# Second attention: values by one product per 32 tokens, repeated tokens and a head mask on GpSimd

## The chip, the cores and the metric

The kernel runs on one core of one Trainium2 chip. The metric is the time of one execution in microseconds (us). All data are float32, but for the warm-up and mask operands, which are bfloat16.

## What is computed

x is 8 images of 32 channels and 16 x 16 pixels. The first layer is an attention over the 256 pixels of an image with 32 channels, followed by a group norm; its result is taken as 256 tokens of 32 channels per image. Then comes the second attention, in windows of 16 tokens with four heads of 8 channels:

```python
qkv = layer_norm(t) @ w_qkv.T                  # windows of 16 tokens, 4 heads of 8
attn = softmax(mask(q @ k.T * 8 ** -0.5))      # causal inside the window
t = t + (attn @ v) @ w_proj.T + b_proj
p = softmax(layer_norm(t) @ router_w + router_b)   # 8 experts, the two best
t = t + sum over the two best of share * (layer_norm(t) @ expert_w[e] + expert_b[e])
```

## The kernel before

The 8 images are two groups of four; a tile of a group holds 4 images x 32 channels on the 128 partitions and 256 tokens as columns. All work of a stage is issued for group 0 and then for group 1. Each engine has its own list of steps in an order that is written out by hand, and runs it strictly in that order; a step begins with waits on the semaphores of its producers. So a step that waits holds everything behind it on its engine.

The steps around the change, in the second attention:

- VectorE's ln_apply0 (L926) writes ln_out, the normalised tokens. TensorE's project1 (L458, L459) makes keys and queries from them. VectorE's keys1 and ScalarE's queries1 (L733), with last_query1 of VectorE, lay them out; TensorE's scores1 (L490) makes the scores of both groups.
- VectorE takes the maximum and subtracts it (L963, L967), ScalarE's softmax1 is the exponent (L743), VectorE sums and inverts (L972, L976). The multiplication by the inverse sum is GpSimd's first_normalise1 for group 0 (L291) and VectorE's last_normalise1 for group 1 (L980).
- TensorE's project_v1 (L467) makes the values. For a pair of windows (32 tokens) and each head there is a product with weights wv1 that are zero outside of this head's channels, so that the 128 rows of the result are (head, token), and a row holds only its own head's channels. A quarter (g, n) is four pairs, 16 products. ScalarE's values1 (L739) copies a quarter from PSUM to v1.
- TensorE's turn1 (L499) transposes the probabilities, two transposes per (g, n); ScalarE's turned1 (L749, even quarters) and VectorE's turned1 (L987, odd quarters) copy them with a mask of the windows. TensorE's average1 (L507) multiplies values and probabilities, and ScalarE's attended1 copies the result for ln_center1 (L437).

GpSimd's list after the first attention is widen0 twice (L277), first_normalise1, and apply_gate3 twice (L284). TensorE's list runs project1(0), project1(1), center_input(0), scores1 of both groups, the four quarters of project_v1, center_input(1), then the turns and averages. ScalarE's list runs queries1 of both groups, softmax1(0), values1(0, 0), softmax1(1), and the other three quarters of values1.

Of the kernel before, what the change touches and what calls it, by code (L numbers as in the profile page):

```python
# [18 lines left out]
P = 128  # L19
B, C, HH, WW = 8, 32, 16, 16  # L20
# [35 lines left out]
    "first": {"wq0": P, "wk0": P, "bq0": 1, "bk0": 1, "bv0": 1, "gamma": 1, "gn_w": 1, "gn_b": 1, "b_proj": 1,  # L56
              "eps": 1},
    "values": {"wv0": P},
    "second": {"ident": P, "ones": P, "gather4": P, "center": P, "mean32": P, "head_of_k": HEADS,
               "own_window": 2, "member4": CH_PER_NORM, "rank": EXPERTS},  # L60
    "third": {"wq1": P, "wk1": P, "wv1": HEADS * P, "w_proj": P, "w_proj_t": P, "router_w": GATES,
              "router_b": HALVES * GATES, "expert_b": P},
    "fourth": {"copies": GB * P, "expert_w": CHUNKS * C},
    "fifth": {"spread": CHUNKS * P},
# [16 lines left out]
def build(nc, x, packs, out):  # L81
# [3 lines left out]
    with ExitStack() as ctx:  # L85
# [12 lines left out]
        def const(part, name):  # L98
# [4 lines left out]
        wv0 = const("values", "wv0")  # L103
        bq0, bk0, bv0, gamma, gn_w, gn_b, b_proj, eps = (
            const("first", n) for n in ("bq0", "bk0", "bv0", "gamma", "gn_w", "gn_b", "b_proj", "eps"))
        ident, ones, gather4, center, mean32, head_of_k, own_window, member4, rank = (
            const("second", n) for n in LAYOUT["second"])
        wq1, wk1, wv1, w_proj, w_proj_t, router_w, router_b, expert_b = (const("third", n) for n in LAYOUT["third"])
        copies = const("fourth", "copies").rearrange("p (b m) -> p b m", b=GB)
# [36 lines left out]
        centered = per_group("centered", [P, T])  # L146
        q1 = per_group("q1", [P, WINDOWS, GB, WIN])
        k1 = per_group("k1", [P, WINDOWS, HEADS, WIN])
        v1 = per_group("v1", [P, PAIRS, GB, C])

        ROWS1 = QUADS * HEADS * 2
# [12 lines left out]
        def routes(name, inner=EXPERTS):  # L164
# [42 lines left out]
        q1_done, k1_done, k1_ready, score1_done, shifted1_ready, exp1_ready, inv1_ready = (  # L207
            sem(n) for n in ("q1_done", "k1_done", "k1_ready", "score1_done", "shifted1_ready", "exp1_ready",
                             "inv1_ready"))
        prob1_ready = [sem(f"prob1_ready_{g}") for g in range(GROUPS)]  # L210
        center_proj_done, center_proj_ready, pv1_done, attn1_ready = (sem(n) for n in (
            "center_proj_done", "center_proj_ready", "pv1_done", "attn1_ready"))
        logit_done, top2_ready, exp2_ready, gate_ready, gate_t_done, gate_t_ready = (
# [45 lines left out]
        @block.gpsimd  # L259
        def _(pool):  # L260
            pool.memset(warm[:], 0.0).then_inc(warm_ready, 1)  # L261

            pool.wait_ge(loaded["first"], 16)
            pool.tensor_tensor(gamma_bv[:], gamma, bv0, ALU.mult).then_inc(gamma_bv_ready, 1)
            pool.wait_ge(gamma_bv_ready, 1)
            for g in range(GROUPS):
                pool.wait_ge(x_loaded[g], 16)
                pool.tensor_scalar(x_bias[g][:], x_in[g][:], gamma_bv[:], None, ALU.add).then_inc(x_bias_ready, 1)
            for g in range(GROUPS):
                pool.memset(q1[g][:], 0.0).then_inc(q1_zeroed, 1)  # L270
            for g in range(GROUPS):
                pool.memset(gate[g][:], 0.0).then_inc(gate_zeroed, 1)

            def widen0(g):

                pool.wait_ge(inv0_ready, g + 1)
                pool.tensor_copy(inv0_wide[g][:], inv0[g][:].unsqueeze(3).broadcast_to([P, HALVES, GB, C]))\  # L277
                    .then_inc(inv0_wide_ready, 1)

            def apply_gate3(g):  # L280

                pool.wait_ge(spread3_ready, g + 1)
                pool.wait_ge(copied_ready[g], 2)
                pool.tensor_tensor(gated[g][:, 3 * CHUNKS:, :], spread3[g][:],  # L284
                                   copied[g][:, 3, :].unsqueeze(1).broadcast_to([P, CHUNKS, T]), ALU.mult)\
                    .then_inc(gated3_ready, 1)

            def first_normalise1():

                pool.wait_ge(inv1_ready, 1)  # L290
                pool.tensor_tensor(prob1[0][:], exp1[0][:],  # L291
                                   inv1[0][:].unsqueeze(2).broadcast_to([P, ROWS1, WIN]), ALU.mult)\
                    .then_inc(prob1_ready[0], 1)

            widen0(0)
            widen0(1)
            first_normalise1()
            apply_gate3(0)
            apply_gate3(1)

# [14 lines left out]
        def _(pe):  # L315
# [145 lines left out]
            def project_v1(g, n):  # L461


                for p in range(4 * n, 4 * n + 4):
                    tokens = ln_out[g][:, p * PAIR:(p + 1) * PAIR]
                    for h in range(HEADS):
                        last = mm(bank[g][h * PAIR:(h + 1) * PAIR, n, (p % 4) * P:(p % 4 + 1) * P], tokens,  # L467
                                  wv1[:, h * P:(h + 1) * P], start=True, stop=True)
                last.then_inc(v1_done[g], 1)

            def mask_scores1(g):
# [21 lines left out]

            def turn1(g, n):
                pe.wait_ge(prob1_ready[g], 1)
                pe.wait_ge(v1_ready[g], n + 1)
                rows = HEADS * 2
                for q in range(2 * n, 2 * n + 2):
                    last = nc.tensor.transpose(bank[g][:, n, (q % 2) * P:(q % 2 + 1) * P],  # L499
                                               prob1[g][:, q * rows:(q + 1) * rows, :], ident)  # L500
                last.then_inc(turn1_done[g], 1)

            def average1(g, n):
                pe.wait_ge((turn1_even, turn1_odd)[n][g], 2)
                for p in range(4 * n, 4 * n + 4):
                    for b in range(GB):
                        last = mm(bank[g][b * C:(b + 1) * C, PV1_BANK, p * PAIR:(p + 1) * PAIR], v1[g][:, p, b, :],  # L507
                                  prob1_t[g][:, p // SIDES, p % SIDES, b, :, :], start=True, stop=True)
                if n == 1:
                    last.then_inc(pv1_done, 1)  # L510
# [103 lines left out]
            mask_scores1(1)  # L614
            project1(0)
            project1(1)
            center_input(0)
            scores1(0)
            scores1(1)
            project_v1(0, 0)  # L620
            project_v1(0, 1)
            project_v1(1, 0)
            project_v1(1, 1)
            center_input(1)
            turn1(0, 0)
            turn1(0, 1)
# [28 lines left out]
        def _(act):  # L655
# [80 lines left out]

            def values1(g, n):
                act.wait_ge(v1_done[g], n + 1)
                act.activation(v1[g][:, 4 * n:4 * n + 4, :, :], bank[g][:, n, :], ACT.Copy).then_inc(v1_ready[g], 1)  # L739

            def softmax1(g):
                act.wait_ge(shifted1_ready, g + 1)
# [51 lines left out]
            ln_rsqrt0(1)  # L794
            queries1(0)
            queries1(1)
            softmax1(0)
            values1(0, 0)
            softmax1(1)
            values1(0, 1)  # L800
            values1(1, 0)
# [417 lines left out]
def shape_constants():  # L1219

    row = np.arange(P)
    same = (row[:, None] // C == row[None, :] // C) / C
    t = row % PAIR
    own = t[:, None] // WIN == np.arange(2)[None, :]
    values = {
        "ident": np.eye(P),
        "ones": np.ones((P, P)),
        "gather4": row[:, None] // CH_PER_NORM == row[None, :] // CH_PER_NORM,
        "center": np.eye(P) - same,
        "mean32": same,  # L1230
        "head_of_k": (row % C // HD)[:, None] == np.arange(HEADS)[None, :],
        "own_window": own,
        "member4": (row % CH_PER_NORM)[:, None] == np.arange(CH_PER_NORM)[None, :],
        "rank": np.broadcast_to(EXPERTS - np.arange(EXPERTS), (P, EXPERTS)),
    }
    return np.concatenate([values[n].astype(np.float32) for n in LAYOUT["second"]], axis=1)
# [18 lines left out]
    return (row[:, None] // C == col[None, :] // P) & (row[:, None] % C == col[None, :] % C)  # L1255


def only_head(w, h):

    out = np.zeros_like(w)  # L1260
    out[:, h * HD:(h + 1) * HD] = w[:, h * HD:(h + 1) * HD]
    return out


def lay_out(a):
    def per_channel(w):
        return np.tile(w, GB)[:, None]

    w_qkv = a["L1_attn_w_qkv"]
    expert_rows = a["L1_ffn_expert_w"].reshape(EXPERTS * C, C)  # L1270
    bias = np.zeros((P, P), np.float32)
    for b in range(GB):
        bias[b * C + EXPERTS:b * C + 2 * EXPERTS, b * C:(b + 1) * C] = a["L1_ffn_expert_b"]
    return {
        "first": np.concatenate(
            [block_diagonal(a[f"L0_conv_W{n}"].T) for n in "qk"]
            + [per_channel(a[f"L0_conv_b{n}"]) for n in "qkv"]
            + [np.broadcast_to(a["L0_conv_gamma"], (P, 1)), per_channel(a["L0_conv_gn_w"]),
               per_channel(a["L0_conv_gn_b"]), per_channel(a["L1_attn_b_proj"]),
               np.full((P, 1), 1e-5, np.float32)], axis=1),  # L1280
        "values": block_diagonal(a["L0_conv_Wv"].T),
        "second": shape_constants(),
        "third": np.concatenate(
            [block_diagonal(w_qkv[n * C:(n + 1) * C].T) for n in range(2)]
            + [block_diagonal(only_head(w_qkv[2 * C:].T, h)) for h in range(HEADS)]
            + [block_diagonal(a["L1_attn_w_proj"].T), block_diagonal(a["L1_attn_w_proj"])]
            + [block_diagonal(a["L1_ffn_router_w"]),
               np.broadcast_to(np.tile(a["L1_ffn_router_b"], HALVES * GB), (P, HALVES * GATES)), bias], axis=1),
        "fourth": np.concatenate([token_copies().astype(np.float32)] + np.split(expert_rows, CHUNKS), axis=1),
        "fifth": gate_spread(),  # L1290
        "mask": causal_mask(),
    }
# [16 lines left out]
```

## Time and profile before

| what | value |
|---|---|
| time, median of 3 runs | 56.32 us (56.15 to 56.8) |
| profiled execution | 56.8 us |
| span of the profiled execution, first to last instruction | 54.9 us |
| mean granted TensorE clock | 0.993 |
| busy: TensorE, VectorE, ScalarE, GpSimd | 47.2, 37.3, 30.0, 9.2 us |

The span is what the trace shows; 1.9 us of the execution lie outside it. Times in the trace are microseconds from the span's start. Busy time of TensorE is modelled from pipelined products, so what counts there is when products start and what they wait for.

### The profile page before, as it was taken

The numbers are of one execution on the slowest core, as the hardware profiler recorded it, in microseconds if no ns is written. First come the engines' busy times: TensorE is split into PE (matmuls) and PEld (weight loads), VectorE is DVE, ScalarE is ACT, GpSimd is POOL, SyncE is SP. The second block draws the span as 40 slices with busy tenths as digits, with TensorE's granted clock in tenths as the row PEclk, the third lists the DMA queues.
The fourth block names the chain that finished last, engine by engine and source line by source line (L and its number), as shares of the span: only waits on it lengthen the run. The fifth ranks groups of instructions, "written<-read, shape, count | busy, mean of one in ns | idle before, by whom it ended". The sixth has DMA issues, their size and how long they took to land.

```text
span 54.9 us, 1510 instructions
## 1 busy us (share of the span) xinstructions
PE 47.2 (86%) x603; PEld 32.6 (59%) x603; DVE 37.3 (68%) x105; ACT 30.0 (55%) x86; POOL 9.2 (17%) x17
## 2 busy tenths in 40 slices
PE   2999993999699988997989999989999996898700
PEld 0338453779585543443758998857998865463300
DVE  0000379999999887604998999691569997789430
ACT  1703159999954307468495388695763856621000
POOL 3019990002002000000000006100000000358100
PEclk9999999999999999999999999999999999999997
DMA  0545889100000000000000000000000000000022
GB/s 0 138 151 127 247 316 329 65 0 0 0 0 12 0 0 0 0 0 0 0 6 6 12 0 12 0 0 12 0 0 0 0 0 0 0 0 0 0 96 96
DMA packets 1478, 2.23 MB, mean 41 GB/s; under 512 B 176, under 2 KB 1088, under 8 KB 1472
## 3 DMA queue, kind: packets, MB, share of 16 engines
q1 hardware_dynamic: 1328, 2.01, 11.6%
q10 hardware_dynamic: 144, 0.14, 0.8%
q8 instruction: 4, 0.07, 0.5%
q14 instruction: 2, 0.02, 0.1%
HBM read 1.89 MB, written 0.26 MB: 39 GB/s over the span
## 4 chain that ended last, share of the span: by engine, by line
PE 52%; DVE 28%; ACT 10%; issue 4%; POOL 1%; DVEq 0%; ACTq 0%; POOLq 0%
PE bank L467 7%; DVE prob_t L865 6%; PE bank L538 6%; DVE neg_max L860 6%; PE bank L320 5%; PE bank L545 4%; PE bank L365 4%; ACT q L733 4%; PE bank L339 3%; PE bank L507 3%; DVE gated L1097 3%; PE bank L437 2%; PE bank L490 2%; PE bank L570 2%; PE bank L516 2%
## 5 line engine op out<-in xcount | busy, mean ns | idle before, releaser
L674 ACT ACTIVATE prob<-bank,neg_max 128x256 f32<-128x256 f32 x16 | 7.3, 489 | 0.6 <-DVE neg_max L855 0.6
L320 PE MATMUL bank<-warm 128*128 128x512 bf16 x13 | 4.6, 492 | 1.1 <-POOL warm L261 1.1
L846 DVE TENSOR_SCALAR q<-bank,pack_first 128x256 f32<-128x256 f32 x2 | 1.0, 478 | 5.9 <-PE bank L343 5.9
L284 POOL TENSOR_TENSOR gated<-spread,copied 128x512 f32<-128x512 f32 x2 | 2.5, 1270 | 14.0 <-ACT spread L771 14.0
L860 DVE TENSOR_REDUCE neg_max<-bank 128x2 f32<-128x512 f32 x7 | 4.6, 682 | 0.0
L1097 DVE TENSOR_TENSOR gated<-bank,copied 128x512 f32<-128x512 f32 x6 | 3.8, 683 | 0.9 <-PE bank L545 0.9
L380 PE MATMUL bank<-pack_second,prob 128*128 128x128 f32 x32 | 4.2, 276 | 0.0
L865 DVE COPY prob_t<-bank 128x512 f32<-128x512 f32 x6 | 3.9, 664 | 0.0
L380 PEld LDWEIGHTS bank<-pack_second,prob 128*128 128x128 f32 x32 | 3.5, 141 | 0.5 <-issue 0.3
L291 POOL TENSOR_TENSOR prob<-exp,inv 128x512 f32<-128x512 f32 x1 | 1.1, 1058 | 16.4 <-DVE inv L976 16.4
L467 PE MATMUL bank<-pack_third,ln_out 128*32 128x128 f32 x128 | 3.7, 273 | 0.0
L538 PE MATMUL bank<-centered,pack_fourth 128*128 128x256 f32 x16 | 3.6, 379 | 0.0
L674 ACT ACTIVATION_READ_ACCUMULATOR prob<-bank,neg_max 128x1 f32 x16 | 3.5, 221 | 0.0
L467 PEld LDWEIGHTS bank<-pack_third,ln_out 128*32 128x32 f32 x128 | 3.4, 110 | 0.1
L538 PEld LDWEIGHTS bank<-centered,pack_fourth 128*128 128x128 f32 x16 | 3.0, 190 | 0.4
L733 ACT ACTIVATE q<-bank 32x256 f32<-32x256 f32 x7 | 2.6, 374 | 1.1 <-PE bank L459 1.0
L365 PE MATMUL bank<-k,q 32*128 32x256 f32 x32 | 2.3, 400 | 0.9 <-DVE q L846 0.9
L666 ACT ACTIVATE k<-bank,pack_first 128x256 f32<-128x256 f32 x2 | 0.9, 473 | 3.7 <-PE bank L339 3.7
L320 PEld LDWEIGHTS bank<-warm 128*128 128x128 bf16 x13 | 1.4, 127 | 2.6 <-issue 1.1
L545 PE MATMUL bank<-gate_t,pack_fifth 32*128 32x256 f32 x32 | 2.3, 399 | 0.7 <-ACT gate_t L766 0.7
L739 ACT ACTIVATE v<-bank 128x512 f32<-128x512 f32 x4 | 2.4, 595 | 0.6 <-PE bank L467 0.5
L570 PE MATMUL bank<-gated,pack_fourth 128*32 128x256 f32 x32 | 2.1, 384 | 0.5 <-DVE gated L1097 0.5
(122 smaller groups left out, 103.2 us busy)
## 6 DMA issues: line engine op xcount, KB each, us to landing
pack_third<-in_pack_third SPq DMA_DIRECT2D x1, 624.0 KB, 4.9
pack_second<-in_pack_second SPq DMA_DIRECT2D x1, 329.0 KB, 3.0
pack_fourth<-in_pack_fourth SPq DMA_DIRECT2D x1, 288.0 KB, 4.6
x_in<-in_x SPq DMA_DIRECT2D x2, 128.0 KB, 2.8
out_tokens<-result SPq DMA_DIRECT2D x2, 128.0 KB, 1.7
pack_first<-in_pack_first ACTq DMA_DIRECT2D x1, 132.0 KB, 3.0
pack_fifth<-in_pack_fifth SPq DMA_DIRECT2D x1, 128.0 KB, 4.4
pack_values<-in_pack_values SPq DMA_DIRECT2D x1, 64.0 KB, 2.8
```

Source lines behind the costliest of these rows:

```text
L320: mm(bank[g][:, FILL_BANK, :], warm[:, 0:P], warm[:].unsqueeze(1).broadcast_to([P, 2, T]), start=True, stop=True)
L365: scored = mm(scores0_at(g, b, half), q0[g][rows, half * P:(half + 1) * P], k0[g][rows, :], start=True, stop=True)
L380: last = nc.tensor.transpose(bank[g][:, b, col:col + P], prob0[g][:, half, b, to * P:(to + 1) * P], ident)
L467: last = mm(bank[g][h * PAIR:(h + 1) * PAIR, n, (p % 4) * P:(p % 4 + 1) * P], tokens, wv1[:, h * P:(h + 1) * P], start=True, stop=True)
L538: last = mm(bank[g][:, COPY_BANK[n], j * T:(j + 1) * T], copies[:, 2 * n + j, :], centered[g][:], start=True, stop=True)
L545: return mm(bank[at_g][:, at, k * T:(k + 1) * T], spread[rows, k, :], gate_t[g][rows, :], start=True, stop=True)
L570: last = mm(bank[g][b * C:(b + 1) * C, EXPERT_BANK, 0:T], expert_w[:, k, :], gated[g][:, b * CHUNKS + k, :], start=False, stop=(k == CHUNK ...
L674: act.activation(prob0[g][:, half, b, :], scores0_at(g, b, half), ACT.Exp, bias=neg_max0[g][:, half, b:b + 1], accum_out=sum0[g][:, half, ...
L733: act.activation(q1[g][rows, :, b, :], bank[g][rows, Q1_BANK, 0:T].rearrange("p (w t) -> p w t", w=WINDOWS), ACT.Copy, scale=float(HD) ** ...
L860: v.tensor_reduce(neg_max0[g][:, :, b], bank[g][:, b, :].rearrange("p (h t) -> p h t", h=HALVES), AX, ALU.max, negate=True).then_inc(max0_ ...
L865: v.tensor_copy(prob0_t[g][:, b, :, :], bank[g][:, b, :]).then_inc(turned0_dve[g], 1)
L1097: v.tensor_tensor(gated[g][:, b * CHUNKS:(b + 1) * CHUNKS, :], bank[at_g][:, at, :].rearrange("p (k t) -> p k t", k=CHUNKS), copied[g][:, ...
```

## The change

The values of a pair of windows come from one product. Its weights on TensorE's left side are the 32 tokens of all four images, written four times side by side, once per head, into a new tile ln_wide; GpSimd's widen_tokens makes it from ln_out. The other operand wv1 is the plain value matrix without zeroed heads, so a row (head, token) now holds the channels of all heads. ScalarE's values1 copies this to a new tile all_v1, and GpSimd's own_head multiplies it with a new mask head_of_row, a quarter at a time, into v1, which zeroes the other heads' channels. project_v1 waits for ln_wide, turn1 waits for all_v1 instead of v1, and average1 waits for v1. The first quarter of project_v1 moves ahead of scores1, center_input(0) moves behind the last quarter, values1(0, 0) moves ahead of softmax1(0). The packed constants change in width: "third" loses three times 128 columns, "second" gains 32.

```diff
-               "own_window": 2, "member4": CH_PER_NORM, "rank": EXPERTS},
-    "third": {"wq1": P, "wk1": P, "wv1": HEADS * P, "w_proj": P, "w_proj_t": P, "router_w": GATES,
+    "second": {"ident": P, "ones": P, "gather4": P, "center": P, "mean32": P, "head_of_k": HEADS, "head_of_row": C,
+    "third": {"wq1": P, "wk1": P, "wv1": P, "w_proj": P, "w_proj_t": P, "router_w": GATES,
...
+        ln_wide = per_group("ln_wide", [P, PAIRS, HEADS, PAIR])
+        all_v1 = per_group("all_v1", [P, PAIRS, GB, C])
...
+            def widen_tokens(g):
+                pool.wait_ge(ln_ready, g + 1)
+                pool.tensor_copy(ln_wide[g][:], ln_out[g][:].rearrange("p (a t) -> p a t", t=PAIR).unsqueeze(2)
+                                 .broadcast_to([P, PAIRS, HEADS, PAIR])).then_inc(ln_wide_ready, 1)
+
+            def own_head(g, n):
+                if (g, n) == (0, 0):
+                    pool.wait_ge(loaded["second"], 16)
+                pool.wait_ge(all_v1_ready[g], n + 1)
+                some = slice(4 * n, 4 * n + 4)
+                shape = [P, 4 * GB, C]
+                pool.tensor_tensor(v1[g][:, some, :, :].rearrange("p a b c -> p (a b) c"),
+                                   all_v1[g][:, some, :, :].rearrange("p a b c -> p (a b) c"),
+                                   head_of_row.unsqueeze(1).broadcast_to(shape), ALU.mult).then_inc(v1_ready[g], 1)
+
             widen0(0)
             widen0(1)
+            widen_tokens(0)
+            widen_tokens(1)
+            own_head(0, 0)
+            own_head(0, 1)
             first_normalise1()
+            own_head(1, 0)
+            own_head(1, 1)
             apply_gate3(0)
             apply_gate3(1)
...
             def project_v1(g, n):
+                pe.wait_ge(ln_wide_ready, g + 1)
                 for p in range(4 * n, 4 * n + 4):
-                    tokens = ln_out[g][:, p * PAIR:(p + 1) * PAIR]
-                    for h in range(HEADS):
-                        last = mm(bank[g][h * PAIR:(h + 1) * PAIR, n, (p % 4) * P:(p % 4 + 1) * P], tokens,
-                                  wv1[:, h * P:(h + 1) * P], start=True, stop=True)
+                    last = mm(bank[g][:, n, (p % 4) * P:(p % 4 + 1) * P], ln_wide[g][:, p, :, :], wv1,
+                              start=True, stop=True)
                 last.then_inc(v1_done[g], 1)
...
             def turn1(g, n):
                 pe.wait_ge(prob1_ready[g], 1)
-                pe.wait_ge(v1_ready[g], n + 1)
+                pe.wait_ge(all_v1_ready[g], n + 1)
...
             def average1(g, n):
+                pe.wait_ge(v1_ready[g], n + 1)
                 pe.wait_ge((turn1_even, turn1_odd)[n][g], 2)
...
             project1(0)
             project1(1)
-            center_input(0)
+            project_v1(0, 0)
             scores1(0)
             scores1(1)
-            project_v1(0, 0)
             project_v1(0, 1)
             project_v1(1, 0)
             project_v1(1, 1)
+            center_input(0)
             center_input(1)
...
             def values1(g, n):
                 act.wait_ge(v1_done[g], n + 1)
-                act.activation(v1[g][:, 4 * n:4 * n + 4, :, :], bank[g][:, n, :], ACT.Copy).then_inc(v1_ready[g], 1)
+                act.activation(all_v1[g][:, 4 * n:4 * n + 4, :, :], bank[g][:, n, :], ACT.Copy)\
+                    .then_inc(all_v1_ready[g], 1)
...
+            values1(0, 0)
             softmax1(0)
-            values1(0, 0)
             softmax1(1)
             values1(0, 1)
...
+        "head_of_row": row[:, None] // PAIR == np.arange(C)[None, :] // HD,
...
-            + [block_diagonal(only_head(w_qkv[2 * C:].T, h)) for h in range(HEADS)]
+            + [block_diagonal(w_qkv[2 * C:].T)]
```

## Rows read from the trace of the kernel before

**Rows 1.** The chain that ended last, shares of the span by engine.

```profile
PE 52%; DVE 28%; ACT 10%; issue 4%; POOL 1%; DVEq 0%; ACTq 0%; POOLq 0%
```

**Rows 2.** The chain from 30.8 to 38.9 us, and its last products: start, length, what.

```profile
30.82 3.63 PE bank L467 x128
34.45 0.63 PE bank L431 x2
...
36.23 1.50 PE bank L507 x114
37.73 1.21 PE bank L437 x4
...
51.19 1.10 PE bank L570 x16
```

**Rows 3.** TensorE's timeline: start, length, line, shapes, count.

```profile
27.24 0.38 PE L459 MATMUL bank<-ln_out,pack_third 128*128 128x256 f32 x1
...
28.40 2.42 PE L490 MATMUL bank<-k,q 128*64 128x64 f32 x64
...
34.92 1.04 PE L499 MATMUL bank<-pack_second,prob 128*128 128x128 f32 x8
```

**Rows 4.** Line 352, the first attention's values: ns shortest/median/longest, first and last start.

```profile
L352 PEld LDWEIGHTS bank<-pack_values,x_in x8: 186/192/192, 12.3 to 13.1; 128*128 128x128 f32 x8
```

**Rows 5.** ScalarE's timeline in the second attention.

```profile
26.85 2.77 ACT L733 ACTIVATE q<-bank 32x256 f32<-32x256 f32 x7 [0.99 <-PE bank L459]
...
31.05 0.63 ACT L743 ACTIVATE exp<-shifted 128x512 f32<-128x512 f32 x1 [1.44 <-DVE shifted L967]
...
32.39 0.62 ACT L743 ACTIVATE exp<-shifted 128x512 f32<-128x512 f32 x1
32.91 0.59 ACT L739 ACTIVATE v<-bank 128x512 f32<-128x512 f32 x1
```

**Rows 6.** GpSimd's timeline over the span, with the ScalarE row ahead of L284.

```profile
4.04 1.83 POOL L268 TENSOR_SCALAR x_bias<-x_in,gamma_bv 128x256 f32<-128x256 f32 x2
5.82 1.84 POOL L270 MEMSET q<- 128x1024 f32 x2
...
12.98 0.40 POOL L277 COPY inv_wide<-inv 128x256 f32<-128x256 f32 x1 [4.81 <-DVE inv L869]
...
33.41 1.06 POOL L291 TENSOR_TENSOR prob<-exp,inv 128x512 f32<-128x512 f32 x1 [16.38 <-DVE inv L976]
...
46.90 0.60 ACT L771 ACTIVATE spread<-bank 128x512 f32<-128x512 f32 x1 [0.73 <-PE bank L545]
...
47.57 1.26 POOL L284 TENSOR_TENSOR gated<-spread,copied 128x512 f32<-128x512 f32 x1 [13.11 <-ACT spread L771]
49.69 1.27 POOL L284 TENSOR_TENSOR gated<-spread,copied 128x512 f32<-128x512 f32 x1 [0.85 <-ACT spread L771]
```

**Rows 7.** VectorE's timeline in the second attention.

```profile
25.08 0.42 DVE L926 TENSOR_TENSOR ln_out<-bank,ln_rstd 128x256 f32<-128x256 f32 x1 [2.18 <-ACT ln_rstd L711]
...
30.33 0.69 DVE L967 TENSOR_TENSOR shifted<-bank,max 128x512 f32<-128x512 f32 x1
...
34.29 0.72 DVE L980 TENSOR_TENSOR prob<-exp,inv 128x512 f32<-128x512 f32 x1
35.56 1.66 DVE L987 TENSOR_SCALAR prob_t<-bank,pack_second 128x256 f32<-128x256 f32 x4 [0.55 <-PE bank L499]
```

**Rows 8.** Stretches: busy us of PE, PEld, DVE, ACT, POOL, granted clock, DMA.

```profile
37.80:41.60 3.80, 3.80 (x25) 3.36 (x26) 2.10 (x9) 2.49 (x8) 0.00 (x0) 1.00 0.02 4
...
53.50:54.00 0.50, 0.00 (x0) 0.00 (x0) 0.00 (x0) 0.00 (x0) 0.00 (x0) 1.00 0.60 211
54.00:54.50 0.50, 0.00 (x0) 0.00 (x0) 0.00 (x0) 0.00 (x0) 0.00 (x0) 0.69 0.16 51
```

**Rows 9.** The load of the packed weights: size and us from issue to landing.

```profile
pack_third<-in_pack_third SPq DMA_DIRECT2D x1, 624.0 KB, 4.9
```

More of the change, by code:

```diff
@@ L58 @@
     "values": {"wv0": P},
-    "second": {"ident": P, "ones": P, "gather4": P, "center": P, "mean32": P, "head_of_k": HEADS,
+    "second": {"ident": P, "ones": P, "gather4": P, "center": P, "mean32": P, "head_of_k": HEADS, "head_of_row": C,
                "own_window": 2, "member4": CH_PER_NORM, "rank": EXPERTS},
-    "third": {"wq1": P, "wk1": P, "wv1": HEADS * P, "w_proj": P, "w_proj_t": P, "router_w": GATES,
+    "third": {"wq1": P, "wk1": P, "wv1": P, "w_proj": P, "w_proj_t": P, "router_w": GATES,
               "router_b": HALVES * GATES, "expert_b": P},
@@ L105, in build @@
             const("first", n) for n in ("bq0", "bk0", "bv0", "gamma", "gn_w", "gn_b", "b_proj", "eps"))
-        ident, ones, gather4, center, mean32, head_of_k, own_window, member4, rank = (
+        ident, ones, gather4, center, mean32, head_of_k, head_of_row, own_window, member4, rank = (
             const("second", n) for n in LAYOUT["second"])
@@ L209, in build @@
                              "inv1_ready"))
-        prob1_ready = [sem(f"prob1_ready_{g}") for g in range(GROUPS)]
+        prob1_ready, all_v1_ready = (
+            [sem(f"{n}_{g}") for g in range(GROUPS)] for n in ("prob1_ready", "all_v1_ready"))
+        ln_wide_ready = sem("ln_wide_ready")
         center_proj_done, center_proj_ready, pv1_done, attn1_ready = (sem(n) for n in (
@@ L1255, in token_copies @@
     return (row[:, None] // C == col[None, :] // P) & (row[:, None] % C == col[None, :] % C)
[L1258 to L1262, printed above, removed]
 def lay_out(a):
```

## Prediction

> **What bounds the kernel now.** I read the chain of waits first, to see whose time the end is made of: TensorE holds 52% of it and VectorE 28%; GpSimd holds 1% [rows 1]. Then the same chain in the stretch of the second attention, 30.8 to 38.9 us [rows 2]. The reader is to see that TensorE runs there nearly without a gap: the 64 value products (128 records, since a float32 product is two) for 3.63 us, centring, four transposes, a wait of under a microsecond for their copies, then average1 for 1.50 us, and at 37.73 the work on the output projection, to which everything later is tied. Then the timelines of the other engines in that stretch, to see what would be late next: ScalarE [rows 5], GpSimd [rows 6], VectorE [rows 7]. GpSimd does one thing here, the normalisation of group 0, from 33.41 to 34.47, and it is the last input of the first transpose, at 34.92 [rows 3, 6]. So GpSimd is nearly idle over the span, and still it sits directly ahead of the path in this place. That is the row on which the forecast turns.
>
> **The value products.** Before: 128 records in 3.63 us, 28.4 ns each, because the four 32-column products of one pair of windows run beside each other [rows 2]. After: 16 products with 128 columns of weights, 32 records. Their nearest row is the value projection of the first attention, four products of just this shape: eight weight loads start from 12.3 to 13.1 us, 0.8/7 = 0.114 us apart [rows 4]. 32 x 0.114 = 3.65 us. So four times fewer instructions cost the same time; I take a gain of zero. The two start times are read to 0.1 us, so the pace lies between 0.10 and 0.13 us and the sum between 3.2 and 4.1 us; three quarters of it stand ahead of a wait of 1.5 us (below), which hides either end.
>
> **Where they are put.** The first quarter (8 records, 0.91 us) moves ahead of scores1. TensorE ends the last projection at 27.62 and the first scores start at 28.40 [rows 3], held by ScalarE's query copies, of which the last ends at 29.62 [rows 5]. project_v1(0, 0) now waits for the repeated tokens: ln_out of group 0 ends at 25.50 [rows 7], and GpSimd copies 128x1024. Bounds of that copy: two zeroings of 128x1024 took 1.84 us, 0.92 apiece, and four times the 0.40 us of the 128x256 copy with a repeat is 1.60 us [rows 6]; I take 1.4, the copy's row being the same operation. It ends near 27.0, the quarter runs from 27.6 to 28.5, and the scores move by 0.1 us at most, which the query copies of group 1 (29.62) hide. The cover is about 0.6 us. If the copy ran at the pace of the 128x256 tensor_scalar (1.83 us for two [rows 6]), it would take 3.6 us and the scores would come 1.6 us late; that is another operation than this one, so it stays an outer end to which I give no weight of its own. center_input(0) leaves this place for one behind the products, where TensorE now has time. What is queued behind the new wait on TensorE is scores1 of both groups.
>
> **ScalarE.** values1(0, 0) moves ahead of the first exponent, into the idle time from 29.62 to 31.05 [rows 5]; 0.6 us fits. values1(0, 1) stays behind the second exponent, at 32.91, and ends at 33.50, as now. VectorE's chain up to the probabilities of group 1 (34.29 + 0.72 = 35.01 [rows 7]) isn't touched. The order of the copies is cost at nothing.
>
> **GpSimd, the term that decides.** Before, first_normalise1 starts at 33.41. After, GpSimd's order is own_head(0, 0), own_head(0, 1), first_normalise1, own_head(1, 0), own_head(1, 1). The first runs near 30.3 to 31.5 and harms nobody. The second waits for values1(0, 1), and the normalisation stands queued behind it, though its own input was there by 33.41. Let x be the time of one mask product (128x512, two inputs in SBUF). Rows for it: 1.06 us for the normalisation, whose second input repeats each number 16 times, and 1.26 and 1.27 us for the gating, whose second input is repeated as a whole, outside [rows 6]. The mask is repeated outside too, so I take 1.27 and keep 1.06 as the other end. From ScalarE to GpSimd 0.07 us pass (47.50 to 47.57 [rows 6]); I use the same from GpSimd to TensorE. Then:
> - own_head(0, 1): 33.57 to 34.84; normalisation of 1.06 us to 35.90; own_head(1, 0) to 37.17; own_head(1, 1) to 38.44; average1(1, 1) from 38.51, one quarter of 1.50 us, to 38.89. Before, average1 ended at 37.73 [rows 2]. The end of average1 thus moves by 3x - 2.655 = +1.15 us.
> - The second way to the same place: the first transpose moves from 34.92 to 35.97, +1.05; VectorE's last masked copy, which ended at 35.56 + 1.66 = 37.22 [rows 7], moves with it to 38.27. It had 0.10 us to spare (average1(1, 1) could start at 37.355 = 37.73 - 0.375, less 0.04 for the hand-over), so this way gives x - 0.315 = +0.95 us.
> The later of the two sets it: +1.15 at x = 1.27, and +0.75 (by the second way) at x = 1.06.
>
> The Trainium skill bears on x: GPSIMD Engine Reference, section on elementwise cycle accounting, gives 4497 ns for a two-input tensor_tensor of 2048 float32 per partition. A quarter of that is an estimate of 1.12 us, with which the sum would be +0.81 us; this case's three rows lie on both sides of it.
>
> **What follows.** Attended1, centring, routing and gating are tied to the end of average1 and keep their distances; TensorE is busy for 3.80 of the 3.80 us that follow [rows 8], so nothing there takes the delay back. Nothing is gained early: pack_third shrinks by 384 columns, 192 of its 624 KB, and is needed by the first preparation only, long after it landed (4.9 us from its issue [rows 9]); pack_second grows by 16 KB.
>
> **Sum.** The profiled execution: span 54.9 us, 56.8 with what lies around it, so 1.9 us outside, left as it is. 56.8 + 1.15 = 57.95. That execution is 0.48 us above the median of the runs, 56.32; on the median the same shift gives 57.47, which I call 57.5 us, 2% more.
>
> **Rivals.**
> - The mask product is cheap, and the kernel isn't slower. If GpSimd ran it at the pace of its zeroing (half of 0.92 us for half the elements [rows 6], x = 0.46), x - 0.315 leaves +0.15 us: 56.5 us. It decides from x = 0.875 downward, where the shift is 0.56 us, 1% of the time; below 0.315 there is no loss at all. For it: the normalisation at 1.06 shows that the form matters. Against it: no row with two inputs is under 1.06. 18%, 4 of these for a gain elsewhere that makes it faster by over 1%.
> - VectorE is shut out by GpSimd. VectorE's last_normalise1 is due at 34.29 and reads two tensors from SBUF; GpSimd would now be inside own_head(0, 1) until 34.84 and has the next instruction ready. If the two exclude each other for whole instructions, VectorE runs from 34.84 to 35.56, the normalisation on GpSimd starts some 0.8 us late, and the shift becomes 1.15 + 0.8 = 1.95 us: 58.3 us. Against it: in the trace the same VectorE instruction started 0.18 us before GpSimd's normalisation ended and took 0.724 us, against 0.69 for the same size with one input in PSUM [rows 6, 7]; had it been held to 34.47 it would have taken some 0.87. GpSimd's spans are rough, so 12%. The Trainium skill has such a rule (SBUF — State Buffer, section on who interferes with whom): a VectorE instruction with two SBUF inputs and a GpSimd instruction that reads SBUF exclude each other, and whichever starts first holds the interface. By that rule this rival is what happens; by the 0.724 us it is not.
> - The clock falls. TensorE idles from about 34.4 to 35.97 and works sparsely to 38.5. At the end of the program the granted clock stayed at 1.00 (2.4 GHz) to 54.0, 1.7 us after the last product of the program, which ended at 51.19 + 1.10 = 52.29 [rows 2], and fell to 0.69 as a mean of the next half microsecond [rows 8], on its way to 1.2 GHz. The gap here is 1.5 us, shorter. If it fell, the 3.8 busy us behind average1 would take up to 3.8 more: 61.3 us. 5%.
>
> **How the numbers follow.** Forecast (x from 1.06 to 1.27, +0.75 to +1.15, 57.1 to 57.5): 65%. Cheap mask: 18%. Exclusion: 12%. Clock: 5%. The runs of before spread from 56.15 to 56.8, and 1% is about what a measurement of this kernel tells from no change. The forecast and the exclusion hold 77%; a range from 56.7, which takes in the upper part of the cheap case, to 58.3, the exclusion, leaves out about 2 in 10. Slower by over 1%: 65 + 12 + 5, less some of the forecast's low end, whose +0.75 is close to the 0.56 bound: 0.76. Within 1%: 0.19. Faster: 0.05.
>
> **What would show it.** Right: the value products take 3.5 to 3.8 us in all, own_head at 1.06 to 1.27 us, first_normalise1 starting at 34.6 to 34.9 directly behind own_head(0, 1), TensorE idle some 1.5 us ahead of the first transpose, the last quarter of average1 waiting for GpSimd. Wrong: mask products under 0.9 us, last_normalise1 delayed beyond 34.5, scores1 starting late behind the repeated tokens, value products much under 3 us, or a stretch after 38 us with other lengths than before.

## The result and the profile after

The changed kernel takes 58.04 us (median of 12 runs, 57.38 to 59.43); the kernel before, measured beside it, 56.67 us (12 runs, 55.64 to 57.79). The ratio is 1.028, with a 95% interval from 1.0212 to 1.0348: about 1.6 us slower. Ratios here take only the executions of a kernel that lie within 1.5% of its fastest, so this one isn't the ratio of the two medians, 1.024. The forecast was 57.5 us, 1.15 us above the 56.32 known then; the range (56.7 to 58.3) holds the time.

The profiled execution has a span of 56.4 us against 54.9. Two executions are best compared between two events inside the kernel, since their beginnings differ (last section). I use the stage from the start of ln_out of group 0 to the first product of the output projection: before, 25.08 [rows 7] to 37.66 (the first start on line 437; the chain of [rows 2] has its share from 37.73), 12.58 us; after, 24.87 to 39.11, 14.24 us. That is +1.66, and it holds the whole loss: the changed execution reached ln_out 0.21 us earlier, and behind the stage both need the same time (17.2 and 17.3 us), so the spans differ by 1.5. The line of before at which the stage ends:

```profile
37.66 1.28 PE L437 MATMUL bank<-attn,center_proj 128*128 128x256 f32 x4
```

The chain that ended last, after (start, length, what), to be held against [rows 2]:

```profile
32.20 0.63 ACT exp L771
32.83 0.49 ACT all_v L766
33.33 0.07 issue
33.39 1.27 POOL v L312
34.66 1.47 POOL prob L295
36.14 0.04 issue
36.18 0.45 PE bank L525 x2
36.63 0.02 issue
36.66 0.85 ACT prob_t L777 x2
37.50 0.14 issue
37.64 1.54 PE bank L534 x104
39.18 1.20 PE bank L464 x4
```

Before, TensorE held this stretch. Now it runs through ScalarE's second value copy into GpSimd, which holds the chain for 2.74 us with one mask product and, queued behind it, the normalisation. Only then does the first transpose start, at 36.18 instead of 34.92 [rows 3].

The timeline after, GpSimd, VectorE and TensorE, to be held against [rows 3, 6, 7]:

```profile
24.87 0.42 DVE L954 TENSOR_TENSOR ln_out<-bank,ln_rstd 128x256 f32<-128x256 f32 x1 [2.18 <-ACT ln_rstd L738]
...
25.36 2.03 POOL L302 COPY ln_wide<-ln_out 128x1024 f32<-128x1024 f32 x2 [8.55 <-DVE ln_out L954]
...
27.24 1.05 PE L493 MATMUL bank<-pack_third,ln_wide 128*128 128x128 f32 x8
...
28.23 2.39 PE L516 MATMUL bank<-k,q 128*64 128x64 f32 x64
...
30.18 1.28 POOL L312 TENSOR_TENSOR v<-all_v,pack_second 128x512 f32<-128x512 f32 x1 [2.80 <-ACT all_v L766]
30.55 2.75 PEld L493 LDWEIGHTS bank<-pack_third,ln_wide 128*128 128x128 f32 x24
...
33.39 1.27 POOL L312 TENSOR_TENSOR v<-all_v,pack_second 128x512 f32<-128x512 f32 x1 [1.93 <-ACT all_v L766]
...
34.11 1.10 DVE L1008 TENSOR_TENSOR prob<-exp,inv 128x512 f32<-128x512 f32 x1
34.62 1.51 POOL L295 TENSOR_TENSOR prob<-exp,inv 128x512 f32<-128x512 f32 x1
36.09 2.51 POOL L312 TENSOR_TENSOR v<-all_v,pack_second 128x512 f32<-128x512 f32 x2
...
39.11 1.27 PE L464 MATMUL bank<-attn,center_proj 128*128 128x256 f32 x4
```

A mask product takes 1.27 us, the end that the forecast chose. The reader is to see the two normalisations side by side: VectorE's (L1008) took 0.72 before and takes 1.10, GpSimd's (L295) took 1.06 and takes 1.51. They lie over each other and over the mask product that ends at 34.66. Neither lengthening was in the forecast's sum; it had put that among its rivals.

### The profile page after: what moved, and what is told of

It is laid out like the page before. It is cut to its first block, busy times and chain, and to the rows that moved or that the text cites. A ratio compares the mean times of both kernels' runs of the same rounds, so it can differ in the third digit from the quotient of the medians.

```text
span 56.4 us, 1329 instructions
## 1 busy us (share of the span) xinstructions
PE 46.9 (83%) x507; PEld 33.0 (59%) x507; DVE 37.7 (67%) x105; ACT 29.9 (53%) x86; POOL 16.7 (30%) x23
## 4 chain that ended last, share of the span: by engine, by line
PE 46%; DVE 32%; ACT 7%; POOL 5%; issue 4%; DVEq 0%; POOLq 0%
DVE prob_t L893 6%; PE bank L565 6%; DVE neg_max L888 5%; PE bank L347 5%; PE bank L572 4%; PE bank L392 4%; PE bank L366 3%; PE bank L534 3%; POOL prob L295 3%; DVE shifted L995 2%; DVE gated L1125 2%; DVE max L991 2%; POOL v L312 2%; PE bank L464 2%; PE bank L516 2%
## 5 line engine op out<-in xcount | busy, mean ns | idle before, releaser
L312 POOL TENSOR_TENSOR v<-all_v,pack_second 128x512 f32<-128x512 f32 x4 | 5.1, 1272 | 4.7 <-ACT all_v L766 4.7
L302 POOL COPY ln_wide<-ln_out 128x1024 f32<-128x1024 f32 x2 | 2.0, 1042 | 8.5 <-DVE ln_out L954 8.5
L493 PE MATMUL bank<-pack_third,ln_wide 128*128 128x128 f32 x32 | 4.0, 278 | 0.0
L493 PEld LDWEIGHTS bank<-pack_third,ln_wide 128*128 128x128 f32 x32 | 3.8, 192 | 0.1
L281 POOL COPY inv_wide<-inv 128x256 f32<-128x256 f32 x2 | 0.8, 398 | 8.0 <-DVE inv L897 8.0
L777 ACT ACTIVATE prob_t<-bank,pack_second 128x256 f32<-128x256 f32 x4 | 1.6, 475 | 2.4 <-PE bank L525 2.4
```

What stands on the lines that cost most here:

```text
L312: pool.tensor_tensor(v1[g][:, some, :, :].rearrange("p a b c -> p (a b) c"), all_v1[g][:, some, :, :].rearrange("p a b c -> p (a b) c"), h ...
L493: last = mm(bank[g][:, n, (p % 4) * P:(p % 4 + 1) * P], ln_wide[g][:, p, :, :], wv1, start=True, stop=True)
```

## The experiments

The theory after the first trace: three losses add up, all on GpSimd, and the new order of TensorE's list by itself is a small gain. First, GpSimd has three mask products and a normalisation to do in a row between 33.4 us and the end of average1. Second, the normalisation is queued behind a product. Third, VectorE's last_normalise1, with two operands in SBUF, and GpSimd exclude each other. The rivals: the order or the 128-column products themselves cost; the place in the queue is all of it; or the long normalisations have another reason.

All stages below are those of the profiled execution of each run, so each rests on one trace where no second is named, the 12.58 us of the kernel before too. The experiments ran on two chips. On that of the first four the executions of the kernel before scattered from 55.78 to 59.52 us, so no ratio is given there, and the kernels are compared by the stage.

**The order alone.**

```diff
             project1(1)
-            center_input(0)
+            project_v1(0, 0)
             scores1(0)
             scores1(1)
-            project_v1(0, 0)
             project_v1(0, 1)
...
             project_v1(1, 1)
+            center_input(0)
...
+            values1(0, 0)
             softmax1(0)
-            values1(0, 0)
```

> The kernel before, with the change's order alone: the first quarter of project_v1 ahead of scores1, center_input(0) behind the last quarter, values1(0, 0) ahead of softmax1(0); products of 32 columns, no ln_wide, no mask product. Theory (GpSimd's queue is what the change loses by, the order by itself gains): the products end about 0.9 us earlier, the first transpose goes from 34.9 to 34.5 us, where GpSimd's normalisation of group 0 is ready, and the time falls by 0.3 to 0.45 us, to 0.992-0.995 of before. Rival (the order itself costs, by a late first score or a late values1): scores1 starts later than 28.4 and the time is 0.3 us or more above before.

Measured: stage 24.25 to 36.65, 12.40 us, 0.18 below before; median 56.43 us. It was run again beside the later experiments, on their chip:

> The order alone, a second time, on the chip of the others of this call. Theory (a small gain): the stage 12.3 to 12.5 us against 12.58, the time 0.1 to 0.4 us below before. Rival (no gain): the stage 12.55 to 12.65 us.

Measured: stage 25.11 to 37.50, 12.39 us; 56.55 us, ratio to before 0.9894 (0.9831 to 0.9958). Timeline of the first trace, TensorE and GpSimd:

```profile
27.73 2.28 PE L490 MATMUL bank<-k,q 128*64 128x64 f32 x64
...
32.74 1.06 POOL L291 TENSOR_TENSOR prob<-exp,inv 128x512 f32<-128x512 f32 x1 [16.55 <-DVE inv L976]
...
33.85 1.21 PE L499 MATMUL bank<-pack_second,prob 128*128 128x128 f32 x8
...
36.65 1.28 PE L437 MATMUL bank<-attn,center_proj 128*128 128x256 f32 x4
```

So by the stage the order gains, and less than expected. The ratio stands for some 0.6 us, the medians (56.55 and 56.81) for 0.26; what lies above the 0.18 us of the stage isn't explained by these traces. The expected transpose times were from the start of the span; from ln_out the first transpose comes at 33.85 - 24.25 = 9.60 us, before at 9.84. The scores are late by a little: the first score at 27.73 - 24.25 = 3.48 us behind ln_out instead of 3.32, since the moved quarter is just not hidden. With them comes GpSimd's normalisation, which ends at 33.80, just ahead of the first transpose; that is where the gain ends.

**The products and copies without the masks.**

```diff
-                act.activation(all_v1[g][:, 4 * n:4 * n + 4, :, :], bank[g][:, n, :], ACT.Copy)\
-                    .then_inc(all_v1_ready[g], 1)
+                act.activation(v1[g][:, 4 * n:4 * n + 4, :, :], bank[g][:, n, :], ACT.Copy)\
+                    .then_inc(v1_ready[g], 1)
...
-            own_head(0, 0)
-            own_head(0, 1)
             first_normalise1()
-            own_head(1, 0)
-            own_head(1, 1)
```

> The changed kernel without the four mask products on GpSimd: ScalarE writes v1 straight from the 128-column products, so other heads' channels stay in the values (the masking of heads is left out). Theory: first_normalise1 starts at 33.2-33.4 and takes 1.06 us, VectorE's last_normalise1 is back at 0.72 to 0.8 us, the first transpose starts at 34.3-34.6, and the time is 0.2 to 0.5 us below before. Rival (the wide products or the repeated tokens cost): the value products take longer than 3.7 us or scores1 comes late, and the time stays above before.

Timeline of this kernel, GpSimd, VectorE and TensorE:

```profile
33.23 1.06 POOL L295 TENSOR_TENSOR prob<-exp,inv 128x512 f32<-128x512 f32 x1 [5.85 <-DVE inv L1000]
...
34.11 0.72 DVE L1004 TENSOR_TENSOR prob<-exp,inv 128x512 f32<-128x512 f32 x1
...
34.34 1.20 PE L521 MATMUL bank<-pack_second,prob 128*128 128x128 f32 x8
...
35.80 1.57 PE L530 MATMUL bank<-prob_t,v 128*32 128x32 f32 x128 [0.26 <-ACT prob_t L773]
37.30 1.27 PE L460 MATMUL bank<-attn,center_proj 128*128 128x256 f32 x4
```

Stage 24.87 to 37.30, 12.43 us, 0.15 below before, where 0.2 to 0.5 were expected of the time; median 56.44 us. Both normalisations are back at their old lengths. Wide products, repeated tokens and the new order together cost nothing: the whole loss of 14.24 - 12.43 = 1.81 us lies in the mask products and what they hold up.

**The normalisation first in GpSimd's list.**

```diff
-            own_head(0, 1)
             first_normalise1()
+            own_head(0, 1)
```

> The changed kernel with first_normalise1 ahead of own_head(0, 1) in GpSimd's list. Theory (two losses: the queue, and VectorE and GpSimd excluding each other over last_normalise1): the first transpose is back at 34.4-34.7 us, but the chain of three mask products behind the normalisation still ends at 38.2 to 38.7, so the last quarter of average1 waits for it and the time is only 0.1 to 0.6 us below the changed kernel, 0.9 to 1.4 us above before. Rival (only the place in the queue costs): the time is within 0.3 us of before.

Timeline of this kernel, GpSimd, VectorE and TensorE:

```profile
32.73 1.06 POOL L295 TENSOR_TENSOR prob<-exp,inv 128x512 f32<-128x512 f32 x1 [1.76 <-DVE inv L1004]
...
33.62 0.72 DVE L1008 TENSOR_TENSOR prob<-exp,inv 128x512 f32<-128x512 f32 x1
33.75 4.17 POOL L312 TENSOR_TENSOR v<-all_v,pack_second 128x512 f32<-128x512 f32 x3
33.85 1.20 PE L525 MATMUL bank<-pack_second,prob 128*128 128x128 f32 x8
...
36.75 0.46 PE L534 MATMUL bank<-prob_t,v 128*32 128x32 f32 x32 [0.70 <-POOL v L312]
37.98 0.46 PE L534 MATMUL bank<-prob_t,v 128*32 128x32 f32 x32 [0.77 <-POOL v L312]
```

The first transpose comes early again, 9.47 us behind ln_out (24.38), and it doesn't help: the last two quarters of average1 now wait for mask products, 0.70 and 0.77 us. Stage 24.38 to 38.37, 13.99 us (it ends ahead of the fall of the clock that the last section shows), 0.25 below the changed kernel; median 58.07 us. The place in the queue is the smallest part. And the hold has moved with it: VectorE's normalisation is short now, and three mask products take 4.17 us instead of 3.74 (below), one of them 1.72 us instead of 1.27.

**The inverse sums of group 1 in PSUM**, so that last_normalise1 has one operand in SBUF.

```diff
+            def inv1_of(g):
+                return bank[1][:, SCORE1_BANK, T:T + ROWS1] if g == 1 else inv1[0][:]
...
-                v.reciprocal(inv1[g][:], sum1[g][:]).then_inc(inv1_ready, 1)
+                v.reciprocal(inv1_of(g), sum1[g][:]).then_inc(inv1_ready, 1)
...
-                v.tensor_tensor(prob1[1][:], exp1[1][:], inv1[1][:].unsqueeze(2).broadcast_to(rows1), ALU.mult)\
+                v.tensor_tensor(prob1[1][:], exp1[1][:], inv1_of(1).unsqueeze(2).broadcast_to(rows1), ALU.mult)\
```

> The changed kernel with the inverse sums of group 1 in PSUM instead of SBUF, so that VectorE's last_normalise1 reads one tensor from SBUF. Theory (the two engines exclude each other when VectorE reads two tensors from SBUF): last_normalise1 falls from 1.10 to 0.69-0.75 us and GpSimd's first_normalise1 from 1.51 to 1.05-1.1, the first transpose comes 0.45 us earlier, at 35.6-35.8, and the time is 0.3 to 0.5 us below the changed kernel. Rival (the two slow each other by something else, as semaphores or the engine's own load): both spans stay at 1.1 and 1.5 us and the time is that of the changed kernel.

Timeline of this kernel, GpSimd and VectorE:

```profile
33.47 1.27 POOL L312 TENSOR_TENSOR v<-all_v,pack_second 128x512 f32<-128x512 f32 x1 [1.94 <-ACT all_v L766]
...
34.20 0.69 DVE L1011 TENSOR_TENSOR prob<-exp,bank 128x512 f32<-128x512 f32 x1
...
34.70 1.06 POOL L295 TENSOR_TENSOR prob<-exp,inv 128x512 f32<-128x512 f32 x1
35.71 2.52 POOL L312 TENSOR_TENSOR v<-all_v,pack_second 128x512 f32<-128x512 f32 x2
```

Same order, same overlap, one operand in another memory: 0.69 and 1.06 us, as the theory of exclusion has it. Stage 24.94 to 38.74, 13.80 us, 0.44 below the changed kernel. The times don't add to that: the changed kernel wasn't run beside it, and its median, 57.89 us, is close to the 58.04 of the changed kernel's own runs. The rival (another reason) falls, by the lengths of the two instructions.

**Both cures.** The edits of the two runs above together.

> The changed kernel with first_normalise1 ahead of own_head(0, 1) and the inverse sums of group 1 in PSUM. Measured by the stage from the start of ln_out of group 0 to the first product of the output projection (12.58 us in the kernel before, 14.24 in the changed one). Theory (what is left is GpSimd's throughput: the normalisation and three mask products in a row): last_normalise1 at 0.69 us, the three products at 1.24 us each without a gap, the stage 13.4 to 13.7 us, 0.8 to 1.1 above before and 0.25 to 0.5 below the version with the order alone (13.99). Rival (place in the queue and exclusion are the whole loss): the stage is within 0.3 us of 12.58.

Timeline of this kernel, GpSimd and TensorE:

```profile
33.33 1.06 POOL L295 TENSOR_TENSOR prob<-exp,inv 128x512 f32<-128x512 f32 x1 [1.77 <-DVE inv L1007]
34.35 3.74 POOL L312 TENSOR_TENSOR v<-all_v,pack_second 128x512 f32<-128x512 f32 x3
...
38.15 0.46 PE L534 MATMUL bank<-prob_t,v 128*32 128x32 f32 x32 [0.77 <-POOL v L312]
38.53 1.28 PE L464 MATMUL bank<-attn,center_proj 128*128 128x256 f32 x4
```

Stage 24.97 to 38.53, 13.56 us: +0.98 over before; 57.55 us, ratio 1.0204 (1.0146 to 1.0262). (The 13.99 us in the expectation are those of the version with the normalisation first, not of the order alone; this is 0.43 below.) Three products without a gap, and TensorE waits for the last. So more than half of the loss is left when queue and exclusion are gone: it is GpSimd's rate, by the theory, and the next run takes a product away to see.

**The last mask on VectorE**, on top of both cures.

```diff
-            own_head(1, 1)
...
-            values1(1, 1)
...
+            def own_head_dve():
+                dve.wait_ge(v1_done[1], 2)
+                v.tensor_tensor(v1[1][:, 4:8, :, :].rearrange("p a b c -> p (a b) c"),
+                                bank[1][:, 1, :].rearrange("p (r c) -> p r c", c=C),
+                                head_of_row.unsqueeze(1).broadcast_to([P, 4 * GB, C]), ALU.mult)\
+                    .then_inc(last_v1_ready, 1)
...
             last_normalise1()
+            own_head_dve()
             turned1(0)
```

> As the run before, and the mask of the last quarter applied by VectorE on its way out of PSUM (0.69 us, right behind last_normalise1) instead of a copy by ScalarE and a product on GpSimd. Theory (GpSimd's row of products is the loss): the last product on GpSimd ends 1.24 us earlier, the last quarter of average1 waits for VectorE's masked copies instead, which start some 0.5 us late, and the stage is 12.6 to 12.9 us, 0 to 0.3 above before. Rival (VectorE becomes the bound, or 128-column products and repeated tokens cost by themselves): 13.2 us or more.

Timeline of this kernel, GpSimd, VectorE and TensorE:

```profile
33.45 2.52 POOL L312 TENSOR_TENSOR v<-all_v,pack_second 128x512 f32<-128x512 f32 x2
...
33.94 0.69 DVE L1020 TENSOR_TENSOR v<-bank,pack_second 128x512 f32<-128x512 f32 x1
34.53 1.65 DVE L1029 TENSOR_SCALAR prob_t<-bank,pack_second 128x256 f32<-128x256 f32 x4
...
35.11 1.75 PE L539 MATMUL bank<-prob_t,v 128*32 128x32 f32 x128
36.78 1.27 PE L463 MATMUL bank<-attn,center_proj 128*128 128x256 f32 x4
```

One product of four taken off GpSimd, with the ScalarE copy ahead of it, brings the stage to 24.08 to 36.78, 12.70 us, 0.86 below the run before and 0.12 above the kernel before. VectorE does in 0.69 us, out of PSUM, what cost 0.6 on ScalarE and 1.24 on GpSimd. Its time is 56.27 us, ratio 0.9924 (0.9881 to 0.9967), while the stage is longer than before; its profiled execution reached ln_out a microsecond earlier, at 24.08. What of the ratio is owed to the beginning of the executions isn't settled; I don't take it for a gain of the masks.

**The changed kernel again**, beside these.

> The changed kernel as it is, on the chip of the others of this call. Theory: the stage from ln_out to the output projection 14.1 to 14.4 us, own_head at 1.27 us, first_normalise1 at 1.4 to 1.6 and last_normalise1 at 1.0 to 1.2 us; its time 0.5 to 0.9 us above the version with both cures and 1.3 to 1.9 us above the order alone. Rival (the first trace was a chance one): normalisations of 1.06 and 0.72 us.

Measured: 58.02 us, ratio 1.0234 (1.017 to 1.0298); L1008 1.10 us and L295 1.51 us a second time, mask products 1.27. The first trace was no chance. The whole stage can't be read from this execution, as the clock fell inside it (last section), but up to the first transpose, ahead of the fall, it takes 36.47 - 25.16 = 11.31 us, as in the first trace (36.18 - 24.87). The times show less than the stages: the version with both cures is 0.47 us faster by the medians, just under the 0.5 expected, and the intervals of the two ratios overlap. What the cures are worth rests on the stages.

The version to keep is the kernel before with the order alone: in both of its traces the stage is 0.18 to 0.19 us shorter than in the one of before. That the whole 0.9894 is the order's isn't shown.

## Why the prediction came out as it did

**What decides, and its size.** GpSimd, nearly idle, sat directly ahead of the path, and the change gave it a row of products there: this was the forecast's step, and the traces show it. x was taken as 1.27, from the row with the same form of repeat, and is 1.27.

**The split of the loss**, from the stages:

| step | stage us | over before |
|---|---|---|
| order alone | 12.40 | -0.18 |
| order, wide products, repeated tokens, no masks | 12.43 | -0.15 |
| and masks, normalisation first, no exclusion (both cures) | 13.56 | +0.98 |
| and masks, normalisation queued, no exclusion (inverse in PSUM) | 13.80 | +1.22 |
| and exclusion: the changed kernel | 14.24 | +1.66 |

So GpSimd's rate costs 1.13, the place in its queue 0.24 and the exclusion 0.44 us. Taken off in the other order it is the same: from the changed kernel the normalisation first saves 0.25 (13.99), and the inverse in PSUM on top of it 0.43.

**The sum that failed by a term.** The forecast's own case is the fourth line, queue and rate without exclusion: +1.15 was forecast, +1.22 measured. What it lacked is the exclusion, held to be a rival at 12%. The step that failed is the one that spoke against it: "had it been held to 34.47 it would have taken some 0.87". That took a hold to last to GpSimd's recorded end. After the change VectorE's instruction, on record from 34.11, ended at 35.21, 0.55 us after the mask product's end (34.66), and with one operand in PSUM the same instruction takes 0.69. A second SBUF operand by itself costs nothing that shows: in the trace of before, lines 880 (one operand in PSUM) and 885 (both in SBUF), 128x256 and with GpSimd idle, take 0.43 us on average each. So it began to run some 0.14 us before GpSimd's recorded end. Reckoned so, a hold in the trace of before went from 34.29 to only about 34.33, and the 0.72 us there, against 0.69, are what it would leave [rows 6, 7]. So the row that was held against the rival fits it. It doesn't show it by itself: the ends lie 0.54 us apart there (35.01 and 34.47) and 0.55 with the normalisation first (34.34 and 33.79), but in both VectorE also starts 0.88 to 0.89 us behind GpSimd. By the rule in the Trainium skill (SBUF — State Buffer, section on who interferes with whom), two SBUF inputs on VectorE and a GpSimd instruction that reads SBUF exclude each other; the runs agree, 1.10 and 1.51 us with both operands in SBUF, 0.69 and 1.06 with one in PSUM. The rival's price of 0.8 us was too high: GpSimd's normalisation, held until 35.21, ended only 0.92 us later, so it lost about 0.45 of its 1.06. The range held the time because its upper end was put at this rival's price; the sum alone gave 57.5.

**The way to the end.** The forecast had the last quarter of average1 wait for GpSimd. It didn't: after, average1 runs unbroken from 37.64, and own_head had ended by 38.60, ahead of the last quarter's start at about 38.8. The way was a third one that I had not summed, normalisation, first transpose, ScalarE's masked copy, start of average1. It had no slack before (35.34 + 0.84 = 36.18 against 36.23), so it takes the whole shift of the transpose, 1.47 us from ln_out, plus 0.1 us of issue ahead of average1 (0.14 in the chain). The three ways lay within 0.2 us of each other, so the sum for queue and rate stood though the wait that it named didn't come: that is luck.

**What was cost at nothing.** The wide products: eight records in 0.89 us, the other 24 with loads (2.75 - 0.19)/23 = 0.111 us apart, against 0.114 taken; no gain, no loss, as forecast. The repeated tokens took 1.02 us apiece where 1.4 was taken; scores1 started 3.36 us behind ln_out against 3.32. But the order, cost at nothing, is worth 0.18 us by itself, when no mask product holds the transposes.

**The clock.** In the profiled execution of the changed kernel it stayed at 1.00, as argued, through 1.8 us in which TensorE did nothing. In its second profile it fell, and the execution took 59.3 us, not the rival's 61.3, as the clock was back at 1.00 from about 41 us on. So the argument was weaker than it looked (last section).

## What to carry to other kernels

An engine that is 17% busy can still be the next bound: look where its few instructions stand, and queue new work behind them, not ahead. Price work on GpSimd by a row with the same operand form, and sum every way to the point that decides, also those with little slack that don't pass the new work itself. When two engines' instructions overlap, compare their ends as well as their lengths; if VectorE reads two SBUF tensors while GpSimd works, one operand in PSUM may free both.

## What the runs showed of the hardware

The granted clock can fall inside such a kernel. In the profiled execution of the version with the normalisation first it did; stretches of it, columns as in [rows 8]:

```profile
36.00:36.80 0.80, 0.10 (x10) 0.05 (x7) 0.20 (x1) 0.38 (x1) 0.80 (x2) 1.00 0.00 0
36.80:37.40 0.60, 0.41 (x32) 0.30 (x32) 0.00 (x0) 0.00 (x0) 0.60 (x1) 1.00 0.00 0
37.40:38.00 0.60, 0.02 (x4) 0.02 (x4) 0.00 (x0) 0.00 (x0) 0.52 (x1) 1.00 0.10 27
38.00:39.00 1.00, 1.00 (x34) 0.69 (x35) 0.00 (x0) 0.39 (x1) 0.00 (x0) 0.79 0.00 0
39.00:40.00 1.00, 1.00 (x3) 0.87 (x3) 0.05 (x1) 0.47 (x1) 0.00 (x0) 0.50 0.00 0
...
42.00:46.00 4.00, 4.00 (x16) 3.67 (x16) 2.49 (x17) 1.16 (x6) 0.00 (x0) 0.50 0.00 0
46.00:50.00 4.00, 4.00 (x13) 3.29 (x12) 2.59 (x19) 1.61 (x5) 0.00 (x0) 0.65 0.00 0
```

TensorE had worked sparsely from 36 us on; the clock fell to 0.50 (1.2 GHz) behind 38 us, when TensorE was busy again, and this execution took 62.39 us (the others of this version 57.62 to 58.79). In the second profile of the changed kernel it was at 0.50 from 38 to 40 us, and the execution took 59.3 us (median 58.02). What decides it is open: the first profile of the changed kernel had the same 1.8 us without work ahead of the first transpose, and kept 1.00. It isn't the change's doing alone: two executions of the kernel before, of 59.0 and 59.52 us, have a mean granted clock of 0.97.

The beginnings differ from one execution to the next. Of one and the same kernel, the order alone, ln_out came at 24.25 us in one profile and at 25.11 in the other; in the first, the query projection of the first attention held the chain for 0.45 us, in the second for 0.85, at a granted clock of 1.00 on record in both. Why is open. So the times of single executions can differ by 0.86 us with no change in the kernel; the stage between two inner events came out as 12.40 and 12.39 us in these two.
